# Two graph layers: the source logits turned in blocks on VectorE and spread through device memory

### What is the reference?

```python
# layer 0
Xw = x @ Wv + bv
sj, si = Xw @ aw[:d, 0], Xw @ aw[d:, 0]
e = leaky_relu(sj[:, None, :] + si[:, :, None] + ab, 0.2)
alpha = adj * exp(e)
transition = alpha / (alpha.sum(-1) + 1e-12)
H, Xk = 0, x
for k in range(3):
    H = H + Xk @ Wk[k] + bk[k]
    Xk = transition @ Xk
x = layernorm(x + relu(H))
# layer 1
q, k, v = x @ Wq.T + bq, x @ Wk.T + bk, x @ Wv.T + bv
w = adj * exp(q @ k.T)
out = layernorm(x + (w / w.sum(-1)) @ v)
```

### Which lines change?

For graphs 2 to 15 the source logits (column D+1 of u0, one value a node) no longer go through TensorE. VectorE broadcasts the column 32 wide and transposes it in blocks of 32 x 32; ScalarE's queue stores one partition of each block to a line of 2 KB in device memory and loads that line into all 128 partitions (si_row), from which leaky reads. All four projection tiles stand in a row ahead of ty1, pv(2) stands ahead of the x1 transposes, ScalarE does all leaky and exp steps ahead of the x1t copies, GpSimd splits alpha ahead of xt, and the load of adj is issued ahead of the output store.

```diff
+    SI_FIRST = 2
+        si_blocks = sb("si_blocks", [P, T, 32])
+        si_row = sb("si_row", [P, N])
+        si_dram = nc.dram_tensor("si_line", (1, N), f32, kind="Internal").ap()
+            def si_by_dma(self, k):
+                return SI_FIRST <= self.it + k < B
# SyncE
                     load_x(at.slot(2), at.graph(2))
+                    wait(sp, p_ready, at.tile(0, T - 1))
+                    load_adj(at.slot(2), at.graph(2))
...
-                if at.live(0) and at.live(2):
-                    wait(sp, p_ready, at.tile(0, T - 1))
-                    load_adj(at.slot(2), at.graph(2))
# TensorE, a middle step
                 ty2(at)
-                xw(at, (0, 1, 2))
+                xw(at, range(T))
                 for t in range(T):
                     ty1(at, t)
-                xw(at, (3,))
                 pv(at, 0)
-                si_rows(at)
                 pv(at, 1)
+                pv(at, 2)
                 x1_transposes(at)
-                pv(at, 2)
                 pv(at, 3)
                 g_product(at)
                 v_product(at)
# ScalarE
+                    xw_tile(3)
+                if at.si_by_dma(2):
+                    wait(act, si_blocks_ready, at.si_count(2))
+                    wait(act, leaky_ready, at.done(1))
+                    act.dma_start(si_dram.rearrange("o (t b r) -> (o b) t r", t=T, b=4),
+                                  si_blocks[0:P:32, :, :]).then_inc(si_stored, 16)
                 if at.live(-1):
...
-                if at.live(0) and at.live(2):
-                    xw_tile(3)
...
+                if at.si_by_dma(2):
+                    wait(act, si_stored, 16 * at.si_count(2))
+                    act.dma_start(si_row[:, :], si_dram.to_broadcast([P, N])).then_inc(si_loaded, 16)
                 if at.live(0):
                     leaky(0)
+                    exp_alpha(0)
                     leaky(1)
-                    exp_alpha(0)
+                    exp_alpha(1)
+                    leaky(2)
+                    exp_alpha(2)
+                    leaky(3)
+                    exp_alpha(3)
                 if at.live(1):
...
# VectorE
-                    xw_steps(at, (0, 1) if at.is_step(-1) else (0, 1, 2))
+                    xw_steps(at, (0, 1) if at.is_step(-1) else range(T))
+                    if at.si_by_dma(2):
+                        wait(dve, u0_ready, at.done(2))
+                        if at.si_count(2) > 1:
+                            wait(dve, si_loaded, 16 * at.si_count(1))
+                        column = u0[:, s2, :, D + 1:D + 2]
+                        dve.transpose(si_blocks[:, :, :], column.to_broadcast([P, T, 32])).then_inc(si_blocks_ready, 1)
...
-                    if at.live(0) and at.live(2):
-                        xw_steps(at, (3,))
# GpSimd, a middle step
-                    xt_split(at)
...
+                    for t in range(T):
+                        alpha_split(at, t)
+                    if at.live(2):
+                        xt_split(at)
```

More of the change, by code:

```diff
@@ L150, in gnn_two_layer_kernel @@
         out_stored = sem("out_stored")
+        si_blocks_ready, si_loaded = sem("si_blocks_ready"), sem("si_loaded")
+        si_stored = sem("si_stored")
         consts_made = sem("consts_made")
@@ L212, in loads, with si_count @@
                 return 16 * ((self.it + k) // 2 + 1)
+            def si_by_dma(self, k):
+                return SI_FIRST <= self.it + k < B
+            def si_count(self, k):
+                return self.it + k - SI_FIRST + 1
             def stores(self, k):
@@ L317, in scores @@
                 for t in range(T):
-                    if t == 2 and at.live(1):
+                    if t == 2 and at.live(1) and not at.si_by_dma(1):
                         wait(pe, leaky_ready, at.done(1))
@@ L615, in step @@
                     xw_tile(2)
-                    if not at.live(0):
-                        xw_tile(3)
+                    xw_tile(3)
[4 more added lines that the diff above has]
+                                  si_blocks[0:P:32, :, :]).then_inc(si_stored, 16)
                 if at.live(-1):
@@ L641, in leaky @@
                     if at.live(2):
-                        if t == 0:
+                        if t == 0 and at.si_by_dma(2):
+                            wait(act, si_loaded, 16 * at.si_count(2))
+                        elif t == 0:
                             wait(act, si_done, at.done(2))
                         wait(act, alpha_lo_ready, at.tile(1, t))
-                        act.activation(alpha[:, t, :], SI[:, :], ACT.Prelu, bias=u0[:, s2, t, D:D + 1],
+                        si = si_row if at.si_by_dma(2) else SI
+                        act.activation(alpha[:, t, :], si[:, :], ACT.Prelu, bias=u0[:, s2, t, D:D + 1],
                                        alpha=NEG_SLOPE).then_inc(leaky_ready, 1)
@@ L674, in step @@
                     exp_alpha(1)
-                leaky(2)
-                if not at.is_step(-2):
+                if at.is_step(-1):
+                    leaky(2)
                     exp_alpha(1)
-                else:
+                    leaky(3)
+                    exp_alpha(2)
+                elif at.is_step(-2):
+                    leaky(2)
                     exp_alpha(2)
                     odd_alpha_hi(1)
-                leaky(3)
-                if not at.is_step(-2):
-                    exp_alpha(2)
+                    leaky(3)
                 if at.live(1):
                     g_tiles()
-                exp_alpha(3)
+                if not at.live(0):
+                    exp_alpha(3)
                 if at.is_step(-2):
@@ L1110, in step @@
             def step(at):
-                if at.live(2) and not at.is_step(-2):
+                if at.is_step(-1):
                     xt_split(at)
[L1113 to L1118, removed]
+                    first_alpha_split(at)
+                elif at.live(1) and at.live(0):
+                    for t in range(T):
+                        alpha_split(at, t)
+                    if at.live(2):
+                        xt_split(at)
                 if at.is_step(-1):
```

### What does the profiler show before the change?

The page is one execution under the profiler, slowest core; times in us unless marked ns, Lnnn a source line. Parts: engine busy times, 40 slices in busy tenths (PEclk is TensorE's granted clock), DMA queues, the critical chain, the costliest instruction groups (busy, mean ns, idle before and its releaser), DMA issues.

```text
span 631.2 us, 12195 instructions
## 1 busy us (share of the span) xinstructions
PE 617.6 (98%) x4254; PEld 573.8 (91%) x4254; DVE 535.4 (85%) x1374; ACT 314.1 (50%) x648; POOL 363.2 (58%) x457
## 2 busy tenths in 40 slices
PE   7999999999999999999999999999999999999995
PEld 6898999999999999999999999999999999999984
DVE  6689888897989889798897888888788897888886
ACT  3554364555536545364554536545364554636534
POOL 3647274683837648284683737648284683834742
PEclk9999999999999999999999999999999999999998
DMA  8601201304031040400304022040400404020001
GB/s 273 219 35 62 74 0 43 126 2 167 2 110 58 1 168 2 166 3 32 137 1 168 1 88 82 2 168 1 159 9 19 150 1 167 2 79 22 35 1 68
DMA packets 12494, 45.74 MB, mean 72 GB/s; under 512 B 1552, under 2 KB 3600, under 8 KB 10384
## 3 DMA queue, kind: packets, MB, share of 16 engines
q1 hardware_dynamic: 11744, 44.18, 19.5%
q10 hardware_dynamic: 688, 0.79, 0.3%
HBM read 36.57 MB, written 8.39 MB: 71 GB/s over the span
## 4 chain that ended last, share of the span: by engine, by line
PE 88%; DVE 6%; DMA 1%; ACT 1%; POOL 1%; issue 1%; SPq 1%; POOLq 0%; DVEq 0%; ACTq 0%
PE bank L339 40%; PE bank L383 13%; PE bank L307 7%; PE bank L385 7%; PE bank L328 4%; PE bank L323 4%; PE bank L324 4%; PE bank L456 2%; PE bank L459 2%; PE bank L455 2%; PE bank L443 2%; DVE p_lo L721 1%; DMA xt<-in_x_t_dram 1%; DVE shared L777 1%; PE bank L396 1%
## 5 line engine op out<-in xcount | busy, mean ns | idle before, releaser
L339 PE MATMUL bank<-y_hi,alpha_hi 128*128 128x256 f32 (+1 forms) x512 | 144.8, 283 | 1.0 <-POOL alpha_lo L1089 0.7
L339 PE MATMUL bank<-y_hi,alpha_lo 128*128 128x256 f32 (+1 forms) x512 | 144.6, 282 | 0.0
L339 PE MATMUL bank<-y_lo,alpha_hi 128*128 128x256 f32 x512 | 144.2, 282 | 0.0
L1033 POOL TENSOR_SCALAR var<-mv 128x2 f32<-128x2 f32 x64 | 18.7, 293 | 174.3 <-DVE mv L874 158.5
L339 PEld LDWEIGHTS bank<-y_hi,alpha_hi 128*128 128x128 f32 x512 | 97.4, 190 | 2.9 <-DVE y_lo L721 0.9
L339 PEld LDWEIGHTS bank<-y_hi,alpha_lo 128*128 128x128 f32 x512 | 97.1, 190 | 0.6
L339 PEld LDWEIGHTS bank<-y_lo,alpha_hi 128*128 128x128 f32 x512 | 97.4, 190 | 0.0
L1089 POOL TENSOR_TENSOR alpha_lo<-alpha,alpha_hi 128x512 fp32r<-128x512 f32 x60 | 92.9, 1549 | 5.0
L607 ACT ACTIVATE xw<-bank 128x256 f32<-128x256 f32 x64 | 24.5, 382 | 120.2 <-PE bank L383 118.3
L339 PE MATMUL bank<-v_hi,p_hi 128*128 128x258 f32 x256 | 74.8, 292 | 0.2 <-DVE p_lo L721 0.2
L339 PE MATMUL bank<-v_hi,p_lo 128*128 128x258 f32 x256 | 72.4, 283 | 0.0
(11 more groups left out here) (132 smaller groups left out, 1802.6 us busy)
## 6 DMA issues: line engine op xcount, KB each, us to landing
adj_sb<-in_adj_t_dram SPq DMA_DIRECT2D x16, 1024.0 KB, 6.1
x_sb<-in_x_dram SPq DMA_DIRECT2D x16, 512.0 KB, 4.9
xt<-in_x_t_dram SPq DMA_DIRECT2D x15, 512.0 KB, 7.2
out_dram<-shared SPq DMA_DIRECT2D x15, 512.0 KB, 2.9
shared<-in_w_all_dram ACTq DMA_DIRECT2D x2, 256.0 KB, 4.2
xt<-in_x_t_dram SPq DMA_DIRECT2D x2, 256.0 KB, 3.5
out_dram<-shared SPq DMA_DIRECT2D x2, 256.0 KB, 2.4
x_bv<-in_bk_dram SPq DMA_DIRECT2D x1, 384.0 KB, 7.2
```

The source lines that it names most:

```text
L339: last = pe.matmul(dst[:, 0:y.shape[-1]], a[:, j, nodes(t)], y[:, j, :], start=(j == 0 and n == 0), stop=(j == T - 1 and n == 2))
```

### How long did it take before?

| | |
|---|---|
| median of three runs | 633.79 us |
| profiled execution, its own time | 632.94 us |
| its span | 631.2 us |
| TensorE matmuls, busy | 617.6 us (98%) |
| VectorE, busy | 535.4 us (85%) |
| GpSimd, busy | 363.2 us (58%) |
| ScalarE, busy | 314.1 us (50%) |
| TensorE waiting for others, whole span | 5.9 us in 8 waits, none above 1.7 us |
| granted TensorE clock | 0.997 |

### What did the forecast say?

TensorE, busy 98% of the span, was taken to bound the kernel. Removing transposes gains at most 14 x 0.44 = 6.2 us, giving 627.6; allowing for possible small waits, the forecast was 629.2 us, range 626.5 to 637.0.

### Faster or slower?

New time over old: 1.0495, so slower.

The changed kernel takes 664.89 us (median of four runs, 664.76 to 665.36) against 633.22 us before: a ratio of 1.0495 with a 95% interval of 1.0477 to 1.0513, so 31.7 us slower. The forecast was 629.2 us, with a range up to 637.0.

The account below looks back on a forecast made before the run.

Parts of the forecast that it names:

- eight steps: ScalarE's four leaky steps and four exponentials between the row's landing and the x1 copy: about 1.1 us a pair.
- The four transposes: TensorE's transposes spreading the source logits over the partitions: 0.44 us a graph removed, at most 6.2 us over fourteen graphs.
- The feared case: Store and loads issued together stretch the row's load to 5 us or more; TensorE waits 1 us per G product; about 642.
- the sum: Times added from last projection tile through store, load and ScalarE's steps: x1 copy ends at 347.2 to 349.2, wanted about 347.6.

### Why was the prediction wrong?

Each number of periods below is of one middle step, read from TensorE's timeline: 37.99 us before the change, 40.14 after it, fourteen times.

**The step that failed.** The prediction said that moving the xt split behind the alpha split takes GpSimd time that was idle, and gave it no price. GpSimd had the time (before the change it stood idle for 9.0 us in a step), but VectorE was at work there. In its new place the xt split runs beside VectorE's multiplies and splits of p, 128 x 512 in fp32 with both inputs in SBUF: 0.68 us each alone, 1.09 us beside the high half and 1.77 us beside the low half of xt. With GpSimd's order alone put back in the changed kernel, the time falls from 664.9 to 644.1 us. **This move is the main cause: 20.8 of the 31.7 us lost.** In a step of the changed kernel, TensorE's projections start 0.7 us later by it, as they wait for the xt split itself, and lose 0.85 us more in waiting for the last y1 ahead of the third tile. Made alone in the kernel before, the move costs 10.9 us (644.1 against 633.2), with 39 us more busy time in VectorE's multiplies and splits of p; there nearly all of it is the wait for y1, 0.67 us a step.

The Trainium skill (page "SBUF — State Buffer", section "Who interferes with whom") says that a VectorE instruction with two SBUF inputs contends with a GpSimd instruction that reads SBUF, and that one with at most one SBUF input outside certain modes doesn't. The traces here agree: VectorE's split of x1, with one input in PSUM, took 1.29 us for its two halves in the kernel before, where the xt split ran beside it, and 1.29 us in the changed kernel, where it didn't.

**The second step that failed.** The prediction asked of the x1 copy only that it be in time for the G product, and of the other moves only whether they add TensorE work. The copy was in time, and they add none. But VectorE's split of x1 stands behind the same copy, and behind it VectorE's residuals and multiplies of alpha, GpSimd's alpha splits and the next second hop. In the kernel before, that split started 2.35 us ahead of G; in the changed kernel it starts at about the same time as G, since ScalarE copies x1 only after the landing of the row and its eight steps (358.87 to 364.00), 1.0 us after TensorE had the first half transposed. With GpSimd's order put back, the chain that ended last runs through the load, these eight steps, the x1 copy, VectorE and GpSimd, and TensorE has only about 13 us of each 38.6 us in it. The period follows the load: 38.56 us where it took 3.41 us, 39.28 where it took 4.09. V then waits for VectorE's residuals (3.21 us for 2.85), the scores for its v splits (5.78 for 5.44), and ty2 for the last alpha split (6.01 for 5.72): less the 0.44 us won, 0.58 us in a period, 8 us over fourteen. The three slowest loads add another 0.2 to 0.7 us each. These are most of the 11 us that are left (644.1 against 633.2).

The moves on TensorE have a price of their own, which the late copies hide. The fourth projection tile, 2.1 us, stood between the first hop and the x1 transposes, while VectorE and GpSimd normalized x1. With the four tiles in a row as the only change to the kernel before, the transposes wait 0.8 us a graph and the kernel takes 646.7 us, 13.9 us more. The change fills this hole with pv(2). With GpSimd's order put back and the x1 transposes and copies ahead again, V and the scores were at 2.86 and 5.44 us and the period did not follow the load, but the time did not fall (646.2 us): the wait went to the transposes, 1.27 us a graph. What the changed kernel would take without the row, with the x1 copies alone moved ahead, or with the load of adj in its old place, was not run.

**Why the two together cost more.** VectorE's late start leaves it no idle time between the x1 split and y1. The chain of the changed kernel stays on VectorE from the one to the other, the slowed p stage included:

```profile
364.00 0.59 ACT x1t_hi L690
...
380.32 1.69 DVE shared L803
382.01 1.69 DVE p_lo L747
...
387.63 0.49 DVE y L824
```

So the xt split's slowdown reaches the end whole: 20.8 us, where it cost 10.5 with the x1 transposes and copies ahead and 10.9 in the kernel before.

**What held.** The four transposes were 0.44 us a graph, and that much is missing from TensorE's stages now. The load took 3.4 us (said: 3.5), the row landed 6.5 us after the last tile (said: 7.0 to 9.0), the first x1 half was copied 12.2 us after it (said: 12.0 to 14.0). That last agreement is in part luck: the row landed 0.5 us ahead of the forecast's early end, and the eight steps behind it took 5.1 us where 4.4 had been added up. The G product hardly waited. The feared case, a load stretched to 5 us by crowding, did not come (3.9 at most). One piece of it did without that cause: late residuals holding V, at 0.38 us a graph. With the transposes back in the changed kernel the time was 680.8 us, so in that order the way through memory gained over the transposes.

So the sum was right about the times of the part that was new, and wrong about what hung behind it and about the move of the xt split.

### What carries over to other kernels?

Before moving work into an engine's idle time, look at what the other engine of the VectorE and GpSimd pair does then, and whether its inputs lie in SBUF: price the move by the rows in which the two already overlap (here one p split of 1.78 us among ones of 0.68 stood in the trace before). A matmul stage that is moved away from a place takes its cover with it: follow the chain that ran beneath it, and compare its length with the work that is left above it. A result that is just in time for the next matmul can still be late for the other engines that read it: follow those too. And when a change has several parts, try them one by one and together, as here one move cost 10.9 us alone and 20.8 us beside the others.

### What did the runs show of the hardware?

Side by side, VectorE and GpSimd went in step: in the stretch from 377.7 to 383.6 of the changed kernel each did four instructions, VectorE in 5.4 us where it needs 2.4 alone (four starts 0.60 us apart), and GpSimd in 5.5 where the same xt split took 3.8 before (343.08 to 346.91). So both lose. A store of 2 KB to device memory and the load of it into 128 partitions took 5.0 us from the first issue to the landing (353.82 to 358.85), and the load 3.3 to 3.9 us over the fourteen graphs, although an output store and a load of xt were issued 1.1 and 1.5 us behind it.
